# The feed-forward's token shift by four queue transfers per item instead of products and copies, with a new order of work

## The edit

The shift products, their eviction and the copy of the lower half are left out; the sync engine issues four transfers on its queue for each item instead, behind one wait for the attention's result. VectorE's statistics wait for 64 on one semaphore (16 for each transfer). The shift matrix and its load are gone. The fillers are 3 pairs instead of 130, all at the first item, and the orders of all five engines and the banks are laid anew (the new strings are left out here).

```diff
 def ffn_groups(it):
-    yield [(("shift",), 1)]
     yield [(("hT",), 1)]
...
-WARM = [Warm(CROSS[0], 0, 40), Warm(CROSS[-1], 1, 90)]
+WARM = [Warm(CROSS[0], 0, 3)]
...
     "sync":
-        "Z4 L2 U4 L1 U8 L1 U16 L1 U4 L1 Z3 W1 Z1",
+        "Z4 L2 U4 L1 F1 U4 F1 U2 L1 U2 F1 U5 F1 U3 F1 U4 F1 U4 L1 F1 U4 L1 Z1 F1 Z2 W1 Z1",
...
+            def shift_units(it):
+                yb, low, high = y[:, it.batch % RING], slice(0, D // 2), slice(D // 2, D)
+                if it.index:
+                    sp.wait_ge(*ps.full(before(it), "hT"))
+                else:
+                    sp.wait_ge(pads_zeroed, 2)
+                sp.wait_ge(*y_attn(same(it, "T")))
+                sp.dma_start(h_l[1:P, :, high], yb[0:P - 1, :, high]).then_inc(shifted.sem, 16)
+                sp.dma_start(h_l[0:1, 1:TILES, high], yb[P - 1:P, 0:TILES - 1, high]).then_inc(shifted.sem, 16)
+                sp.dma_start(h_l[0:1, 0, high], v_win[0:1, 0, high]).then_inc(shifted.sem, 16)
+                sp.dma_start(h_l[:, :, low], yb[:, :, low]).then_inc(shifted.sem, 16)
+                yield
...
# GpSimd
             def ffn_units(it):
                 yb, l = y[:, it.batch % RING], it.layer
-                half = slice(0, D // 2)
-                pool.wait_ge(*y_attn(same(it, "T")))
-                if it.index:
-                    pool.wait_ge(*ps.full(before(it), "hT"))
-                g.tensor_tensor(h_l[:, :, half], yb[:, :, half], one.unsqueeze(1).to_broadcast([P, TILES, D // 2]), ALU.mult).then_inc(lo_ready.sem, 1)
-                yield
                 inverse_root("F", it, h_ready_l)
...
# TensorE
                 pe.wait_ge(layer_in[l], 16)
-                pe.wait_ge(shift_in, 16)
-                pe.wait_ge(*y_attn(same(it, "T")))
-                upper = slice(D // 2, D)
-                to = opens(it, "shift")[:, 0:TILES * D // 2].rearrange("p (t d) -> p t d", t=TILES)
-                mm(to, shift_m[:, 0], yb[:, :, upper], start=True, stop=False, skip_group_check=True)
-                mm(to[:, 1:TILES], shift_m[:, 1], yb[:, 0:TILES - 1, upper], start=False, stop=True,
-                   skip_group_check=True).then_inc(ps.fill(it, "shift"), 1)
-                yield
                 pe.wait_ge(*h_ready_l(it))
...
# ScalarE
                 l = it.layer
-                act.wait_ge(*ps.full(it, "shift"))
-                a(h_l[:, :, D // 2:D], ps.bank(it, "shift")[:, 0:TILES * D // 2].rearrange("p (t d) -> p t d", t=TILES),
-                  ACT.Copy).then_inc(ps.empty(it, "shift"), 1)
-                yield
                 normalise("F", root_ready["F"](it, 0), h_l, h_l).then_inc(h_ready_l.sem, 1)
...
# VectorE
-                dve.wait_ge(*ps.drained(it, "shift"))
-                dve.wait_ge(*lo_ready(it))
+                dve.wait_ge(*shifted(it))
```

More of the change, by code:

```diff
@@ L144 @@
     "sync":
-        "Z4 L2 U4 L1 U8 L1 U16 L1 U4 L1 Z3 W1 Z1",
+        "Z4 L2 U4 L1 F1 U4 F1 U2 L1 U2 F1 U5 F1 U3 F1 U4 F1 U4 L1 F1 U4 L1 Z1 F1 Z2 W1 Z1",
     "gpsimd":
[4 rows of a table removed]
[4 rows of a table added]
     "tensor":
[11 rows of a table removed]
-    "scalar":
[10 rows of a table removed]
-    "vector":
[8 rows of a table removed]
[12 rows of a table added]
+    "scalar":
[11 rows of a table added]
+    "vector":
[9 rows of a table added]
 }
 BANK_TURNS = (
[L187 to L194, removed]
+    "012345670233331456702314531467104267534120674512306745142306713452345062371450174652103476513027456301745173026123015263"
+    "754263014526734571426057340215763201576043156742360124516074531206745371245703214563271041270352637045132745623157431062"
+    "476253157316420731257313576245760134760154371560237145267410541367154267016720516723524136027514376045327164027543051426"
+    "730432513413046250432764015763214576035740325403754231427653012701465371024657124653740237401376417364517643526413540236"
+    "724305143054176320456734526345231473615704571304751420357142036150735043527427063154230612370615470621350621430672145214"
+    "761251426350726103572340651372563401536407213640572136405736406231450731076324507623410753624170536241705326174053102610"
+    "2714604653270146532701465372016453720"
 )
@@ L321, in build @@
         ident_b, mask = mask_set[:, 0:P], mask_set[:, P:3 * P].rearrange("p (v k) -> p v k", v=2)
-        shift_m = sb("shift_m", [P, 2, P])
         one = sb("one", [P, 1])
@@ L421, in build @@
         ident_in, k_in, q_in, v_in, o_in, ones_in = (sem(n) for n in ("ident_in", "k_in", "q_in", "v_in", "o_in", "ones_in"))
-        masks_in, rot_in, second_in, shift_in, bias_in, wd_in = (sem(n) for n in ("masks_in", "rot_in", "second_in", "shift_in", "bias_in", "wd_in"))
+        masks_in, rot_in, second_in, bias_in, wd_in = (sem(n) for n in ("masks_in", "rot_in", "second_in", "bias_in", "wd_in"))
         wqkv_in, layer_in = ([sem(f"{n}{l}") for l in layers] for n in ("wqkv_in", "layer_in"))
@@ L462, in build @@
         y_attn = counter("y_attn", attn)
-        lo_ready = counter("lo_ready", ffn)
+        shifted = Counter(sem("shifted"), [((it,), 64) for it in ffn])
         h_ready_l = counter("h_ready_l", ffn)
@@ L538, in _ @@
             sp.dma_start(layer_set[:, 0], io["layer_set"][0]).then_inc(layer_in[0], 16)
-            sp.dma_start(shift_m, io["c_shift"]).then_inc(shift_in, 16)
             load_x(3)
@@ L544, in _ @@
             sp.dma_start(score_bias, io["score_bias"]).then_inc(bias_in, 16)
-            play(ORDER["sync"], {**{k: chain(feed_units, feeds) for k, feeds in FEED_STREAMS.items()}, "U": chain(output_units, attn), "L": chain(load_units, CROSS[2:])})
+            play(ORDER["sync"], {**{k: chain(feed_units, feeds) for k, feeds in FEED_STREAMS.items()}, "U": chain(output_units, attn), "L": chain(load_units, CROSS[2:]), "F": chain(shift_units, ffn)})
             sp.wait_ge(stored, 16 * sum(len(feeds) for feeds in second.values()))
@@ L1450, in constants @@
     eye = np.eye(P, dtype=np.float32)
-    shift = np.zeros((P, 2, P), np.float32)
-    shift[np.arange(P - 1), 0, np.arange(1, P)] = 1.0
-    shift[P - 1, 1, 0] = 1.0
     q, k = np.arange(P)[:, None] % WIN + WIN, np.arange(P)[None, :]
@@ L1475, in constants @@
     rot = rot.reshape(4, TILES, P, LD).transpose(2, 0, 1, 3)
-    return {"c_ident": eye, "c_shift": shift, "head": head, "own": own, "ones": ones, "rot": rot.astype(np.float32).reshape(P, -1), "mask": mask.reshape(P, -1)}
+    return {"c_ident": eye, "head": head, "own": own, "ones": ones, "rot": rot.astype(np.float32).reshape(P, -1), "mask": mask.reshape(P, -1)}
 def layout(inputs, bf16):
@@ L1519, in layout @@
         "second_weights": np.stack([w1, w2], 1), "second_set": side(inputs["L1_xattn_w_out"], rows(inputs["L1_ffn_b1"]), rows(inputs["L1_ffn_b2"])),
-        "score_bias": bias, "c_ident": c["c_ident"], "c_shift": c["c_shift"],
+        "score_bias": bias, "c_ident": c["c_ident"],
         "mask_set": side(c["c_ident"], c["mask"]).astype(bf16)}
```

## What the kernel has to compute

```python
def shift_token(t):
    t1, t2 = jnp.split(t, 2, axis=-1)
    t2 = jnp.pad(t2, ((0, 0), (1, 0), (0, 0)))[:, :-1]
    return jnp.concatenate([t1, t2], axis=-1)

def _layer(x, wqkv, qs, ksc, wo, lg, lb, w1, b1, w2, b2):
    ...
    x = x + o @ wo
    h = shift_token(x)
    mu = h.mean(-1, keepdims=True)
    var = h.var(-1, keepdims=True)
    h = (h - mu) / jnp.sqrt(var + 1e-05) * lg + lb
    h = h @ w1 + b1
    a, g = jnp.split(h, 2, axis=-1)
    h = a * jax.nn.gelu(g, approximate=False)
    x = x + h @ w2 + b2
    return x
for l in range(DEPTH):
    x = _layer(x, wqkv[l], ...)
```

## Baseline

| what | before |
|---|---|
| time, median of 3 | 598.77 us |
| the profiled execution: its own time, its span | 596.89 us, 595.0 us |
| busy, share of the span: TensorE, ScalarE, VectorE, GpSimd | 91%, 75%, 74%, 66% |
| chain that ended last: TensorE, ScalarE, VectorE, issue, GpSimd | 51%, 21%, 16%, 7%, 5% |
| fillers in the string of TensorE | 130 pairs of products: 40 for the first item, 90 for the last |
| filler pairs from 60 to 480 us, by the second product of each | 19 |
| granted clock, 540 to 560, 560 to 580, 580 to 595 us | 0.95, 0.76, 0.50 |
| TensorE busy in these three stretches | 17.43 of 20, 8.46 of 20, 3.91 of 15 us |

### One profiled run, no edit

One profiled execution on the slowest core, in us unless ns is written; L12 is line 12 of the kernel. 1 busy time (PEld: TensorE's weight loads), 2 busy tenths in 40 slices (PEclk: granted clock), 3 DMA queues, 4 the chain that ended last, 5 costly groups with the idle time before them and its releaser, 6 DMA issues.

```text
span 595.0 us, 15523 instructions
## 1 busy us (share of the span) xinstructions
PE 539.0 (91%) x5896; PEld 391.4 (66%) x5896; DVE 439.4 (74%) x1070; ACT 447.1 (75%) x1176; POOL 391.2 (66%) x239
## 2 busy tenths in 40 slices
PE   6888999999899999999999999998979998989822
PEld 5667666686578766776765757667665786767702
DVE  3949999868857568575546678636897589979786
ACT  3276779867997898698698788789778985955714
POOL 2010689897959899999786899893849444433221
PEclk9999999999999999999999999999998999999875
DMA  9900000102000300200200200200000300000000
GB/s 312 378 2 11 19 19 22 39 3 53 10 2 3 74 19 3 63 1 2 64 1 14 51 1 3 58 17 20 3 2 1 93 21 2 1 19 2 1 18 19
DMA packets 12955, 21.50 MB, mean 36 GB/s; under 512 B 1489, under 2 KB 7505, under 8 KB 12753
## 3 DMA queue, kind: packets, MB, share of 16 engines
q1 hardware_dynamic: 12448, 20.25, 11.4%
q10 hardware_dynamic: 432, 0.25, 0.2%
HBM read 12.11 MB, written 1.05 MB: 22 GB/s over the span
## 4 chain that ended last, share of the span: by engine, by line
PE 51%; ACT 21%; DVE 16%; issue 7%; POOL 5%; DMA 1%; DVEq 0%; ACTq 0%; POOLq 0%
PE ps L841 5%; ACT probs_l L1087 5%; PE ps L910 4%; PE ps L754 4%; PE ps L769 4%; PE ps L899 3%; PE ps L935 3%; PE ps L888 3%; PE ps L869 3%; PE ps L881 2%; PE ps L702 2%; PE ps L942 2%; PE ps L854 2%; DVE neg_max L1246 2%; ACT probsT L1020 2%
## 5 line engine op out<-in xcount | busy, mean ns | idle before, releaser
L624 POOL TENSOR_TENSOR inv_norm<-guarded,minus_half 128x16 f32<-128x16 f32 x32 | 93.3, 2914 | 26.0 <-DVE guarded L1398 25.9
L1087 ACT ACTIVATE probs_l<-ps,neg_max_l 128x128 f32<-128x128 f32 x256 | 90.5, 392 | 10.1 <-DVE neg_max_l L1405 9.8
L640 POOL TENSOR_TENSOR probs_l<-probs_l,row_sum_l 128x1024 f32<-128x1024 f32 x32 | 60.6, 1897 | 23.0 <-DVE row_sum_l L1413 23.0
L628 POOL TENSOR_TENSOR rot_a<-rot_a,rot_b 128x1024 f32<-128x1024 f32 x32 | 75.6, 2363 | 0.0
L1389 DVE TENSOR_TENSOR rot_a<-ps,rot 128x512 f32<-128x512 f32 x64 | 43.8, 685 | 38.8 <-ACT squares L1070 35.0
L841 PE MATMUL ps<-w_qkv,hT_l 128*128 128x512 f32 x128 | 63.2, 605 | 1.1 <-DVE probs L1250 0.6
L633 POOL TENSOR_TENSOR rot_a<-rot_a,inv_norm 128x1024 f32<-128x1024 f32 x32 | 61.0, 1905 | 2.9
L1087 ACT ACTIVATION_READ_ACCUMULATOR probs_l<-ps,neg_max_l 128x1 f32 x256 | 59.5, 232 | 0.0
L1020 ACT ACTIVATE probsT<-ps 128x512 f32<-128x512 f32 (+1 forms) x96 | 44.7, 534 | 13.2 <-PE ps L754 12.8
L1001 ACT ACTIVATE probs<-probs 128x1232 f32<-128x1232 f32 x32 | 39.6, 1239 | 19.2 <-DVE probs L1255 11.7
L1405 DVE TENSOR_REDUCE neg_max_l<-ps 128x4 f32<-128x512 f32 x64 | 41.4, 683 | 12.6 <-PE ps L869 12.3
(11 more groups left out here) (162 smaller groups left out, 1350.5 us busy)
## 6 DMA issues: line engine op xcount, KB each, us to landing
v_win<-v_win SPq DMA_DIRECT2D x56, 128.0 KB, 2.3
bias_t<-score_bias SPq DMA_DIRECT2D x1, 2464.0 KB, 17.1
layer_w<-layer SPq DMA_DIRECT2D x2, 900.0 KB, 10.4
w_qkv<-wqkv SPq DMA_DIRECT2D x2, 768.0 KB, 9.7
v_flat<-value_tables SPq DMA_DIRECT2D x4, 272.0 KB, 2.7
x_res<-x SPq DMA_DIRECT2D x4, 256.0 KB, 6.8
probs_l<-rot SPq DMA_DIRECT2D x1, 768.0 KB, 6.9
out<-x_res SPq DMA_DIRECT2D x3, 256.0 KB, 2.2
```

Of the source, the lines that this page charges most:

```text
L624: g.tensor_tensor(inv_norm[:, t], guarded[:, t], minus_half, ALU.pow).then_inc(norms_inverted.sem, 1)
L628: g.tensor_tensor(rot_a[:, t], rot_a[:, t], rot_b[:, t % 2], ALU.add).then_inc(rot_added.sem, 1)
L640: g.tensor_tensor(w, w, row_sum_l[:, t].unsqueeze(2).to_broadcast([P, LH, P]), ALU.mult).then_inc(probs_ready.sem, 1)
L1087: last = a(probs_l[:, t % 2, tile(hd)], ps.bank(it, "S", t, half)[:, tile(c)], ACT.Exp, bias=neg_max_l[:, t, hd:hd + 1], accum_out=row_sum ...
```

## Forecast, written ahead of the run

TensorE was taken to bound the feed-forward stretch, busy 148.14 of 150 us from 150 to 300 us. Terms -7 + 2 + 3 = -2 us, plus about 1.5 us of gain, gave 595.3 us, between 587 and 604.

## On the chip

The kernel now needs 2.3% more time.

The changed kernel takes 612.54 us (median of 4 runs, 612.23 to 612.90), beside 598.61 us for the kernel before on the same chip: a ratio of 1.0234, 95% interval 1.0216 to 1.0252. It is slower by 14 us, outside the forecast range.

A forecast was written before the change was run, and what follows sets the result against it.

The forecast's parts named there:

- The transfers' delay: Four transfers per item on the SP queue: estimated 4 us against about 1.4 us for products and eviction; +2 us.
- Other batches cover this delay, except in the last feed-forward.: Other batches hide the transfers' delay in every feed-forward but the last, where it adds perhaps +2 us towards the end.
- TensorE relieved in its bound stretch: Shift products (5.6 us) and fillers (about 4 us) leave TensorE: some 10 us less work, 7 us credited.
- the 1.5 us that shorter work on GpSimd and ScalarE was to add: Dropping the copy (4.9 us, GpSimd) and the eviction (3.1 us, ScalarE) should add about 1.5 us of gain.
- Fillers: 19 pairs between 60 and 480 us worth about 4 us; last stage +3 us from earlier clock fall; start uncharged.
- The other side: Low clock through last 75 us and start, transfers holding up window moves: 7 us gain, 12 us loss; slower 0.34.

## Review

### Why the prediction was wrong

The main cause: the transfer of 127 partitions drains about one packet after another, so that each feed-forward gets its input at least 10.9 us behind the attention's end. With that one transfer cut into 112 and 15 rows and nothing else changed, the kernel took 582.9 us instead of 612.5: against the kernel before, measured beside each of them, the ratio fell from 1.0234 to 0.9795, by 4.4% of its time or some 26 us. In the two traces TensorE, with 5610 products in both, stood idle for 83.2 us of 610.4 before the cut and for 62.9 us of 580.1 after it; the rest of the difference is its busy time, 527.2 against 517.2 us, at a mean granted clock of 0.931 against 0.949. In the old order, that of the kernel before, with all its fillers, the four transfers gave 631.3 us and the same cut 597.8 us.

- **The transfers' delay, forecast at 4 us and priced at +2 us.** This is the step that failed: the delay was 10.9 us or more in every item, and the price some 27 us (4.6% of the time before: the changed kernel stands at 1.0234 of it, the same kernel with products in place of the transfers at 0.9777). The forecast took the landing of a transfer of like size, 2.3 us, and added for four issues and narrow rows; the row count was not looked at. The 508 packets of 127 rows took 7.9 us to begin, at most some 70 in a microsecond, and the next issue was held for 6.9 us. With the cut, the last of the packets began 5.7 us behind the first issue, still above the forecast, and the kernel was 2% faster than before. The Trainium skill gives the rule in "DMA: Bandwidth & Descriptors", section "Why a DMA increments its semaphore by 16 and not by 1": the number of engines, up to 16, has to divide the row count, and 127 is divided by none of them but one. The packets bear it out: mostly one every 14 ns with 127 rows, 448 within a microsecond with 112.
- **"Other batches cover this delay, except in the last feed-forward."** They did not. The time lost sits in many items: VectorE waited 38.7 us for the transfers in seven of the eight, and at the first item TensorE stood still for 7.28 us; the granted clock of 140 to 160 us was 0.74. With the rows cut the standstill was 2.09 us and the clock 0.91. In these runs the delay was covered when it was about as long as the wait that was there anyway: in the kernel before, the statistics came 6.2 us behind the attention's end (median), though products and eviction took only 1.4 us in the first item. The 1.4 us left out the copy of the lower half, which waits its turn on GpSimd and ended 5.3 to 8.6 us behind the attention's end in the first four items, and VectorE's own order. So the price should have been taken against 6.2 us, and by that estimate some 5 us would have been free.
- **TensorE relieved in its bound stretch, forecast at -7 us.** Nothing of it was seen, nor of the 1.5 us that shorter work on GpSimd and ScalarE was to add. In the old order the cut transfers took 5.0 us of work off TensorE and 4.3 us off GpSimd, and the time stood at 1.0037 (1.0014 to 1.0059) of before. In the new order products and cut transfers gave 582.6 and 582.9 us. A busy share of 99% did not mean that less work was less time: from 150 to 300 us TensorE's busy time fell from 148.14 to 145.32 us in the old order with cut transfers, and the difference became waiting. What held it instead was not isolated.
- **Fillers, forecast at -4 us in the middle (part of the 10 of which 7 were credited), +3 us at the end and nothing at the start.** In the forecast they about cancelled. With the 127 fillers left out of the kernel before and nothing else changed, it took 606.3 us instead of 596.5, 9.8 us more, at a mean granted clock of 0.934 instead of 0.972. In the traces 1.7 us of 10.5 had come by the first attention's end and 6.5 us came behind the last one's.
- **The new order was priced at nothing, without a reason given.** With products and 3 fillers it took 582.6 us beside 596.5, 2.2% less. That gain hid half of the transfers' loss. Against the old order with equally few fillers it is 23.7 us (606.3 to 582.6), and TensorE stood idle for 60 us of its 578.2 us span there, for 83 us of 605.5 in the old order. By which turns of the order it comes was not tried, nor what the fillers would be worth in it.
- **The other side, 603.5 us.** It named the low clock and transfers holding up the queue. Both occur, but the hold alone is not the cause: with the 127 rows issued last, none of the three others was held for more than 1.85 us, and the kernel took 621.7 us, 4.4% above before. With the four transfers in the old order TensorE waited 13.8 us for window moves.

So the sum was not -2 us but, as shares of the time before, -2.2% for order and fewer fillers together and +4.6% for the transfers as written.

### What to carry to other kernels

A copy of 128 partitions shifted by one has a transfer of 127 rows; cut as here into 112 and 15 rows, it began its packets many at a time. Before a transfer is priced by its bytes, look at how fast its packets begin: here 448 in one microsecond or at most some 70. And a new delay on a chain is to be weighed against the wait that the chain has in the trace, from producer to consumer, not against the busy time of the instructions that it replaces.

### What the runs showed of the hardware

- A transfer of 508 packets of 256 bytes from 127 partitions took some 8 us to drain; 448 packets of 112 partitions began within 1 us.
- While it drains, the next issue on the same queue is held: 6.9 us for three runs of 256 bytes that came next, up to 7.02 us for a window move when the 127 rows came last. The held issue ended 7.6 to 7.9 us after the issue of the 127 rows, whenever it began itself; one that began 14.7 us after them took 0.50 us. Why it is held was not tried.
- A long row in the page's list of issues can be innocent: the 6.9 us stood at a transfer of 0.8 KB, which issued in 0.74 us once the one ahead of it was cut.
- 127 pairs of products whose result nobody reads were worth 9.8 us in the old order; from 20 to 40 us the granted clock without them was 0.74 instead of 1.00.
